# A new order of steps for a four-layer transformer kernel that runs on one core

### What is the reference?

```python
# layers 0, 2, 3 (16 heads of 16; MLP 1024); layer 2 scales its second norm, layer 3 also norms the context
mod = silu(cond) @ ada_w + ada_b                       # shift, scale, gate for both halves
xm = ln(x) * (1 + scale_a) + shift_a
x = x + gate_a * (attend(q(xm), k(xm), v(xm)) @ proj_w + proj_b)
x = x + (attend(q(ln(x)), k(context), v(context)) @ cp_w + cp_b)
xm = ln(x) * (1 + scale_m) + shift_m
x = x + gate_m * (gelu(xm @ fc1_w + fc1_b) @ fc2_w + fc2_b)
# layer 1
x = x + (attend(q(ada_ln(x)), k(ada_ln(context)), v(ada_ln(context))) @ Wp + bp)
```

### What was edited?

The four word lists are replaced: the plain turn, the turn with layer 1, the first turns and the last. Each step of each image is still there once; the buffers, the number of rings and the transfers are the same. In addition the load of a gate row waits for both halves of the layer's gate rows to be stored instead of one, and TensorE's wait for the identity matrix stands ahead of its program instead of ahead of the first step. A function decides from the order which products are cut into column tiles of 32 and which run on the full array (`in_column_tiles`): a group between two score units starts in the form of its first fixed step (transposes are full, value products are tiled) and changes at each fixed step of the other form. The first and last turns are cut here to their first and last lines.

```diff
 
 TURN = """
 F.S0 f.O1 f.PV3 E.H0
-F.S1 P.V E.RES E.H1 P.V.d
-F.S2 P.LN E.H2
-F.S3 E.H3 p.N P.gld A.PR F.X A.PR.d
-G.S0 F.M B.PR B.PR.d R.C
-G.S1 E.F20a E.F20b G.X
-F.T0 E.F20b.d R.N P.Q e.N G.M R.A
-F.T1 e.A p.A P.Q.d P.K F.PV0
-G.T0 c.NC P.RES F.PV1 P.K.d
-P.ld R.LN e.LN F.O0 R.RES G.O0
-G.T1 E.gld c.AC P.ST R.KV R.KV.d E.F21a G.O1 G.PV0
-F.T2 R.Q G.PV1
-F.T3 E.F21b E.F21b.d F.PV2 R.Q.d c.ld
+F.S1 E.H1 P.V
+F.S2 E.H2 P.LN P.V.d
+F.S3 A.PR A.PR.d F.X E.H3
+G.S0 F.M B.PR R.C B.PR.d
+G.S1 E.RES p.N c.ld G.X E.F20a E.F20b E.F20b.d
+F.T0 c.NC e.N e.A R.N P.K P.RES P.K.d G.M
+F.T1 F.PV0 P.gld P.Q P.Q.d
+G.T0 F.PV1 E.F21a R.A
+G.T1 R.LN F.O0 P.ST E.F21b e.LN c.AC E.F21b.d p.A
+F.T2 E.gld G.PV0 R.KV G.O0 R.KV.d G.O1 G.PV1
+F.T3 P.ld R.Q R.Q.d F.PV2 R.RES
 """.split()
 WITH_L1 = """
-F.S0 f.PV3 E.H0
-F.S1 1R.C P.V P.V.d P.LN
-F.S2 P.gld E.H1 f.O1 E.H2
-F.S3 F.X 1R.LN E.RES E.H3
-1G.S0 A.PR F.M A.PR.d
-1G.S1 1G.X B.PR E.F20a
-G.S0 E.F20b 1G.M B.PR.d
-G.S1 E.F21a
-1G.T0 1R.RES E.F20b.d P.Q e.N
-1G.T1 R.N e.A P.Q.d 1G.PV0 R.RES G.X 1G.O0 P.K
-F.T0 E.F21b 1G.PV1
-F.T1 G.M F.PV0 P.K.d R.A
-P.ld 1R.Q E.F21b.d
-G.T0 F.PV1 1G.O1 R.C p.N p.A 1R.KV 1R.Q.d F.O0
-G.T1 G.PV0 1R.KV.d G.O0 R.LN 1B.PR 1p.N 1p.NC
-F.T2 G.PV1 G.O1 R.Q E.gld R.Q.d P.RES
-F.T3 R.KV P.ST 1p.AC 1R.ld 1B.PR.d F.PV2 c.ld 1p.A R.KV.d e.LN
+P.ST
+1G.S0 P.ld 1R.ld 1R.RES E.H0 1R.C
+F.S0 P.V P.V.d P.LN R.C c.ld
+F.S1 f.PV3 E.H1
+F.S2 E.H2 E.H3 f.O1
+F.S3 E.RES F.X 1R.LN 1p.NC A.PR
+1G.S1 A.PR.d B.PR E.F20a B.PR.d 1G.X
+G.S0 1p.AC E.F20b F.M E.F20b.d 1G.M
+G.S1 P.K P.Q G.X P.K.d
+1G.T0 R.N P.Q.d E.F21a G.M p.N
+1G.T1 1G.PV0 e.N 1G.O0 1R.KV R.RES
+F.T0 1G.PV1 1G.O1 E.F21b
+F.T1 R.A F.PV0 1R.Q E.F21b.d e.A
+G.T0 P.gld 1p.N P.RES 1R.KV.d F.PV1 e.LN R.LN
+G.T1 G.PV0 R.KV 1R.Q.d F.O0
+F.T2 G.O0 G.PV1 R.Q G.O1 R.KV.d R.Q.d
+F.T3 p.A 1p.A F.PV2 1B.PR 1B.PR.d E.gld
 """.split()
 
 START = """
-W0.v Z0.ZT Z0.ZC P0.N P0.ld P0.A Z0.ZM Z0.ZX W0.cpb W0.proj Z0.ZL P0.LN Z0.ZA W0.raw Z1.ZL P2.ld W0.fc1 P0.Q
-P1.ld W0.self P0.Q.d Z1.ZA P0.K Z0.ZS0 P0.K.d Z1.ZC Z2.ZL Z2.ZA W0.cross P1.N Z0.ZG Z1.ZM Z1.ZX
-F0.S0 P1.A
-F0.S1 P0.V P0.V.d
-F0.S2 P1.LN Z0.ZS1 Z2.ZC
-F0.S3 Z2.ZG Z3.ZL Z2.ZS1 F0.X Z2.ZM Z2.ZX F0.M
-F0.T0 P2.N Z3.ZC R0.ld P1.Q Z3.ZA P1.Q.d F0.PV0
-F0.T1 P1.K Z2.ZS0
-F0.T2 P1.K.d Z3.ZM F0.PV1 P1.V
-F0.T3 P3.ld F0.PV2 F0.O0 Z3.ZG
...
+P0.N Z0.ZT P0.A P0.ld Z0.ZL Z0.ZC P0.LN Z0.ZM Z0.ZA Z0.ZX P0.K P0.Q P2.ld W0.raw W0.proj P0.V W0.v P1.ld P1.LN
+W0.self P1.N P0.K.d P1.A P0.V.d P0.Q.d P2.N P2.A Z0.ZG Z1.ZA P1.K
+F0.S0 P1.Q P1.K.d
+F0.S1 P1.Q.d Z0.ZS1 P2.LN
+F0.S2 P3.ld W0.fc1 P1.V
+F0.S3 R0.ld P1.V.d W0.fc2 Z2.ZA F0.X
+F1.S0 Z1.ZM
+F1.S1 Z1.ZL Z0.ZS0 F0.M
+F1.S2
+F0.T0 P2.K W0.cross
+F0.T1 Z2.ZL P3.N P0.RES P3.A R0.C Z1.ZC F0.PV0 P2.K.d
+F1.S3 P2.Q
+F0.T2 W0.v2 F0.PV1 P2.Q.d F1.X Z2.ZG F1.M P0.gld
+F0.T3 P5.ld R1.ld Z2.ZS0 W0.cpb F0.O0 Z2.ZM F0.PV2
...
+F2.T3 P2.gld R1.Q G0.O1 P2.RES F2.PV2 R1.Q.d
 """.split()
 TAIL = """
-P15.gld
-F15.S0 F14.PV3 F14.O1 E11.H0 P15.V
-F15.S1 P15.V.d E11.H1
-F15.S2 E11.H2
-F15.S3 A14.PR A14.PR.d F15.X E11.H3 F15.M
...
-G15.S0 B14.PR B14.PR.d E14.N
-G15.S1 E13.F20a E13.F20b E14.gld G15.X G15.M
-G15.T0 E14.LN E14.A
-G15.T1 P12.ST E13.F20b.d G15.PV0 E13.F21a G15.O0 E13.F21b G15.O1 G15.PV1 E14.H0 E14.H2 E14.H1 E14.H3
-E13.F21b.d B15.PR E15.gld E14.F20a B15.PR.d E15.N P13.ST E14.F21a E15.LN E14.F20b E14.RES E15.A E14.F21b
-E15.RES E15.H0 P15.ST E15.H1 E15.H2 E15.H3 E15.F20a E14.F20b.d E15.F21a E15.F20b P14.ST E15.F21b E14.F21b.d
-E15.F20b.d E15.F21b.d
+E12.gld
+F15.S0 E11.H0 E11.H1 R15.NC
+F15.S1 F14.PV3 E11.H2 F14.O1
+F15.S2 P15.V A14.PR P11.ST P15.V.d
+G13.S0 E11.H3 A14.PR.d
+F15.S3 B12.PR E11.RES E11.F20a R14.N B12.PR.d F15.X
+G13.S1 F15.M E11.F20b R14.C E11.F20b.d P15.gld
+F15.T0 E11.F21a G13.M
+F15.T1 F15.PV0 E12.N R14.KV
...
+G14.T1 E12.F21b.d G14.PV0 E13.A R15.KV R15.Q.d E13.H0 R15.KV.d G14.O0 E13.RES E13.H2 G14.PV1 G14.O1 E14.gld
+E13.H1
+G15.S0 E13.H3 B14.PR
+G15.S1 B14.PR.d G15.X E13.F20a E13.F20b P13.ST G15.M E15.gld E13.F21a
+G15.T0 E13.F21b E14.LN
+G15.T1 E13.F20b.d G15.PV0 E14.H0 E14.N E14.H1 E14.A G15.PV1 E14.H2 E13.F21b.d E14.H3 B15.PR E14.F20a E14.F21a
+G15.O0 G15.O1 E14.F20b E15.LN B15.PR.d E14.F21b E15.H0 E15.H2 E15.N E14.RES E15.H1 E15.H3 P15.ST E15.F21a
+E15.A E15.F20a E15.RES P14.ST E14.F20b.d E15.F20b E15.F21b E14.F21b.d E15.F20b.d E15.F21b.d
 """.split()
...
                     x_biased[r].wait_before(sp, m, n, len(gate_now[r]))
                     gated_ready["A" if r == "P" else "E"].wait_before(sp, m, n, len(gate_now[r]))
                     g = 0 if r == "P" else 2
-                    sp.wait_ge(gate_stored, 32 * FULL_BEFORE[m] + 8 * g + 16)
+                    sp.wait_ge(gate_stored, 32 * FULL_BEFORE[m] + 32)
...
 
+            pe.wait_ge(ident_ready, 1)
             for (r, m, step, n, here), tiles in zip(steps, in_column_tiles(steps)):
                 if here is not None:
...
                     in_score = (r, m, step, n)
                 if step == "ZT":
-                    pe.wait_ge(ident_ready, 1)
                     pe.wait_ge(silu_step, 4)
                     for k in range(KC):
                         last = transpose(ps[:, k * nb:(k + 1) * nb], cond[:, k * P:(k + 1) * P], nb)

```

More of the change, by code:

```diff
@@ new lines @@
+F0.S0 P1.Q P1.K.d
[10 more added lines that the diff above has]
+F0.T3 P5.ld R1.ld Z2.ZS0 W0.cpb F0.O0 Z2.ZM F0.PV2
+F1.T0 F0.PV3 F0.O1
+F1.T1 Z2.ZC Z3.ZA A0.PR A0.PR.d
+F2.S0 R0.KV R0.N
+F2.S1 R0.A Z1.ZX F1.PV0 F1.PV1 R0.KV.d
+F1.T2 R0.LN F1.O0 P4.ld
+F2.S2 R0.Q
+F2.S3 F2.X R0.Q.d P3.LN P2.V
@@ L115 @@
+F1.T3 P2.V.d F1.PV2 R0.RES F2.M
+F2.T0 Z2.ZS1 P4.N F1.PV3 P1.gld P3.Q F1.O1
+G0.S0 P1.RES R1.C A1.PR Z3.ZL P3.Q.d A1.PR.d
+G0.S1 Z3.ZM G0.X P4.A P3.K
+F2.T1 R1.N R1.A P3.K.d W0.cp F2.PV0 G0.M F2.O0 Z3.ZS0 Z3.ZG R2.ld Z3.ZS1
+G0.T0 F2.PV1 R1.LN Z2.ZX G0.O0 R1.RES
+G0.T1 G0.PV0 W1.l1 R1.KV
+F2.T2 R1.KV.d G0.PV1 Z3.ZC R3.ld Z3.ZX
+F2.T3 P2.gld R1.Q G0.O1 P2.RES F2.PV2 R1.Q.d
 """.split()
 TAIL = """
-P15.gld
-F15.S0 F14.PV3 F14.O1 E11.H0 P15.V
-F15.S1 P15.V.d E11.H1
-F15.S2 E11.H2
-F15.S3 A14.PR A14.PR.d F15.X E11.H3 F15.M
@@ L122 @@
[L122 to L132, removed]
@@ L133 @@
-G14.T0 R15.A R15.LN E13.A E13.LN G14.O0 R15.Q R15.Q.d
-G14.T1 G14.O1 G14.PV0 R15.KV E12.F21a G14.PV1 E13.H0 R15.KV.d E12.F21b E12.F21b.d E13.RES E13.H1 E13.H2
-E13.gld E13.H3
-G15.S0 B14.PR B14.PR.d E14.N
-G15.S1 E13.F20a E13.F20b E14.gld G15.X G15.M
-G15.T0 E14.LN E14.A
-G15.T1 P12.ST E13.F20b.d G15.PV0 E13.F21a G15.O0 E13.F21b G15.O1 G15.PV1 E14.H0 E14.H2 E14.H1 E14.H3
-E13.F21b.d B15.PR E15.gld E14.F20a B15.PR.d E15.N P13.ST E14.F21a E15.LN E14.F20b E14.RES E15.A E14.F21b
-E15.RES E15.H0 P15.ST E15.H1 E15.H2 E15.H3 E15.F20a E14.F20b.d E15.F21a E15.F20b P14.ST E15.F21b E14.F21b.d
@@ L142 @@
-E15.F20b.d E15.F21b.d
+E12.gld
[7 more added lines that the diff above has]
+F15.T1 F15.PV0 E12.N R14.KV
+G13.T0 F15.PV1 G13.X E11.F21b
+G13.T1 R14.A R14.KV.d G13.PV0 E12.A R14.LN E12.LN R15.AC
+F15.T2 G13.PV1 F15.O0 E11.F21b.d G13.O0 P15.RES G13.O1 R14.Q R14.Q.d
+F15.T3 E13.gld F15.PV2 E12.H1 E12.H0 F15.PV3 F15.O1 E12.H2
@@ new lines @@
+G14.S0 E12.H3 A15.PR E12.RES
+G14.S1 B13.PR G14.X A15.PR.d B13.PR.d P12.ST E12.F20a E12.F20b R15.N G14.M R14.RES E12.F21a E12.F21b R15.LN
+R15.C
+G14.T0 R15.Q E13.N R15.RES E12.F20b.d E13.LN R15.A
+G14.T1 E12.F21b.d G14.PV0 E13.A R15.KV R15.Q.d E13.H0 R15.KV.d G14.O0 E13.RES E13.H2 G14.PV1 G14.O1 E14.gld
[4 more added lines that the diff above has]
+G15.T1 E13.F20b.d G15.PV0 E14.H0 E14.N E14.H1 E14.A G15.PV1 E14.H2 E13.F21b.d E14.H3 B15.PR E14.F20a E14.F21a
```

### What does the profiler show before the change?

One profiled execution on the slowest core, in us unless ns is written; L12 is line 12 of the kernel. 1 busy time (PEld: TensorE's weight loads), 2 busy tenths in 40 slices (PEclk: granted clock), 3 DMA queues, 4 the chain that ended last, 5 costly groups with the idle time before them and its releaser, 6 DMA issues.

```text
span 2519.3 us, 93605 instructions
## 1 busy us (share of the span) xinstructions
PE 2420.9 (96%) x41410; PEld 1605.3 (64%) x41410; DVE 1857.7 (74%) x3532; ACT 1275.0 (51%) x1810; POOL 470.5 (19%) x510
## 2 busy tenths in 40 slices
PE   5789999999999999999999999999999999999998
PEld 3456666666666666666666666666666666666666
DVE  4767777777777777777777777777777677777752
ACT  1345545555555555555455555554555545545443
POOL 0111111211211221111121211211212212121121
PEclk8889999999999999999999999999999999999999
DMA  5422222222222223232122122132231222212211
GB/s 192 133 95 80 76 80 76 76 77 84 96 73 81 96 76 103 82 103 70 58 79 76 58 79 77 68 104 72 83 110 62 88 84 83 85 62 83 85 38 39
DMA packets 143670, 209.28 MB, mean 83 GB/s; under 512 B 14978, under 2 KB 75588, under 8 KB 143268
## 3 DMA queue, kind: packets, MB, share of 16 engines
q1 hardware_dynamic: 143268, 203.30, 23.4%
HBM read 58.34 MB, written 4.39 MB: 25 GB/s over the span
## 4 chain that ended last, share of the span: by engine, by line
PE 80%; DVE 14%; issue 3%; ACT 2%; DMA 0%; POOL 0%; SPq 0%; DVEq 0%; POOLq 0%; ACTq 0%
PE ring L1222 34%; PE o_acc L1382 11%; PE score L1329 10%; PE ring L1218 9%; PE score L1351 8%; DVE row_max_F L1010 6%; DVE row_max_G L1010 5%; PE ring L1176 4%; PE score L1356 3%; ACT probs L1149 2%; DVE o_norm L1037 0%; DVE o_turned L1032 0%; PE ring L1258 0%; DMA room<-in_L_xcond_Wss_kv_dram 0%; DMA gated<-in_cond_dram 0%
## 5 line engine op out<-in xcount | busy, mean ns | idle before, releaser
L1149 ACT ACTIVATE probs<-score 120x2048 f32<-120x2048 f32 (+1 forms) x320 | 601.9, 1881 | 384.8 <-PE score L1356 379.9
L1010 DVE TENSOR_REDUCE row_max_F<-score 128x8 f32<-128x2048 f32 x192 | 438.7, 2285 | 87.0 <-PE score L1329 84.9
L1010 DVE TENSOR_REDUCE row_max_G<-score 128x16 f32<-128x1920 f32 x128 | 276.2, 2158 | 113.4 <-PE score L1329 113.2
L1160 ACT ACTIVATE h_t<-ring,cols 128x256 f32<-128x256 f32 x384 | 161.0, 471 | 326.6 <-PE ring L1222 288.3
L1032 DVE STREAM_TRANSPOSE o_turned<-o_acc 128x512 f32<-128x512 f32 x224 | 160.0, 714 | 201.9 <-PE o_acc L1382 198.8
L1222 PE MATMUL ring<-w_fc,h_t 128*32 128x256 f32 x5184 | 306.6, 381 | 0.0
L1222 PE MATMUL ring<-x_t_E,w_fc 128*32 128x256 f32 x4640 | 273.5, 380 | 0.0
L1222 PEld LDWEIGHTS ring<-w_fc,h_t 128*32 128x32 f32 x5184 | 159.3, 110 | 105.0
L1222 PEld LDWEIGHTS ring<-x_t_E,w_fc 128*32 128x32 f32 x4640 | 146.1, 110 | 98.5
L1382 PE MATMUL o_acc<-probs,v_self 128*17 128x256 f32 x3072 | 205.0, 385 | 0.0
L825 POOL TENSOR_TENSOR x<-x,gated 128x256 f32<-128x256 f32 x96 | 70.7, 737 | 701.0 <-DVE gated L1064 701.0
(11 more groups left out here) (150 smaller groups left out, 4023.4 us busy)
## 6 DMA issues: line engine op xcount, KB each, us to landing
k_F<-k_parts SPq DMA_DIRECT2D x192, 256.0 KB, 2.6
q_G<-q_parts SPq DMA_DIRECT2D x128, 256.0 KB, 2.6
k_G<-k_parts SPq DMA_DIRECT2D x256, 120.0 KB, 2.5
q_F<-q_parts SPq DMA_DIRECT2D x96, 256.0 KB, 2.4
gate_now_P<-gate_rows SPq DMA_DIRECT2D x48, 256.0 KB, 3.2
gate_now_E<-gate_rows SPq DMA_DIRECT2D x48, 256.0 KB, 3.4
x<-in_x_dram SPq DMA_DIRECT2D x16, 256.0 KB, 3.2
out_dram<-x SPq DMA_DIRECT2D x16, 256.0 KB, 3.4
```

The source lines that it names most:

```text
L1010: nc.vector.tensor_reduce(dst, src, AX.X, ALU.max).then_inc(row_max_ready[r].sem, 1)
L1149: nc.scalar.activation(probs[v % 2][0:keys, :, :], score[0:keys, :].rearrange("p (h q) -> p h q", h=2 * GROUPS), ACT.Exp, scale=SCALE).the ...
L1160: last = nc.scalar.activation(h_t[:, c, :], ps[:, c % 2 * NT:(c % 2 + 1) * NT], ACT.Gelu_apprx_tanh, bias=col(m, "fc1", c))
```

### What were the times without the change?

| what | value |
|---|---|
| profiled execution, its time | 2521.09 us |
| its span | 2519.3 us |
| TensorE (PE) busy | 2420.9 us, 96% |
| VectorE (DVE) busy | 1857.7 us, 74% |
| ScalarE (ACT) busy | 1275.0 us, 51% |
| GpSimd (POOL) busy | 470.5 us, 19% |
| chain that ended last | PE 80%, DVE 14%, issue 3%, ACT 2% |
| mean granted TensorE clock | 0.986 |
| 0 to 200 us: PE busy, four stretches of 50 us | 24.74, 39.58, 39.45, 39.21 us |
| the same: granted clock | 0.83, 0.80, 0.86, 0.90 |
| 2400 to 2520 us: PE busy, 50 + 50 + 20 us | 46.55, 46.38, 13.67 us |

### What was expected?

The prediction took TensorE to bound the kernel nearly everywhere, with only the opening having much idle time. Its terms summed as 2520.5 - 12 - 9 - 4 = 2495.5 us, forecast as 2496 us with a range of 2474 to 2515.

### Faster or slower?

Faster: a run takes 2.5% less time than it did.

The kernel after takes 2459.16 us (2457.38 to 2461.51 in 4 runs) against 2521.59 us beside it: ratio 0.9754, 95% interval [0.9738, 0.9771], 62 us less. The profiled execution's span is 2457.7 us against 2519.3. The forecast was 2496 us, with a range of 2474 to 2515.

What follows compares the result with a forecast made beforehand.

Steps and rivals of the forecast that it cites:

- waits in the turns with layer 1: Turns with layer 1: TensorE's waits cost about 19 us over 1,050 us; two thirds, 12 us, would be won.
- fewer changes between column tiles and the full array: Groups of plain turns and turns with layer 1: 82 changes of tile form at 0.11 us, 9 us won.
- the two ends: Opening and last turns: 2 us from the opening and 1.7 us from the last turns, together 4 us won.
- score units back to back with nothing between them: Opening: the second image's score units start among the first's, but with nothing between some, so only 2 us won.
- three quarter products instead of two: Last turns: three quarter products instead of two cover the last image's norm, 1.7 us won.
- all 34 waits of a score unit for a row maximum: Layer 1's attention: largest wait row, 7.0 us; the gap between its two units holds only one projection and two transposes.
- the thin gap that the prediction named: New order: some gaps remain thin, among them H0 with the context's transposes; no size of its own.
- The premise that they can win nothing from waits: Plain turns: TensorE is busy 49.90 of 50 us and products stay, so waits can give nothing.
- The way to the other side: VectorE's delayed work and rings held longer add 1 us to each of 44 turns, about 2535 us; slower had chance 0.10.
- the other two terms: Fewer changes of tile form inside groups, 9 us, and the opening with the last turns, 4 us.

### Why was the prediction wrong in size and right in sign?

**What was said and what came.** The prediction forecast 2496 us, a gain of 25 us; measured were 2459 us, a gain of 62. Its terms were 12 us from waits in the turns with layer 1, 9 us from fewer changes between column tiles and the full array, and 4 us from the two ends. The main cause of the 62 us is that TensorE, which bounds the kernel, waits less and stands at its lower clock for less time, above all at the two ends and in the turns with layer 1: its idle time fell from 98.4 to 62.9 us and its busy time for the same products from 2420.9 to 2394.8. With one word list replaced at a time the kernel before gained 22 us by the first turns, 22 by the turn with layer 1, and 6 by the last turns (14 with the one load that they need). Inside the first turns the largest piece is the modulation of later layers, moved out of the opening: 13 to 17 us. The stretches, cut at equal work, measured 21.8 us in the first turns, 21.6 with layer 1, 6.5 in the plain turns and 11.7 in the last turns.

**The step that failed: the two ends at 4 us.** They gave 33.5 us, more than half of the result. The opening was priced at 2 us by one observation, that the new order has score units back to back with nothing between them. That is true, and TensorE still waits there for VectorE's row maxima: in the opening those waits on row_max_F and row_max_G are 16.3 us before and 13.9 after, 2.4 us less. The opening's other 19 us had no term. They lay in other waits, which could be read before, and in the clock:

```profile
PE ring L1258 <- DMA room<-in_L_xcond_Wss_kv_dram: 5.3, 1, 5.3
PE ring L1176 <- DVE x_t_E L922: 4.5, 3, 3.2
```

These are two of TensorE's waits of the kernel before in its first 135 us: for layer 1's modulation weights (none in after) and for rows that VectorE writes for the modulation's transposes (0.6 us in after). The old order has this work, which nothing needs for another 100 us, ahead of and among the first score units. With only these steps put back into the new kernel it took 2474.5 us, 17 us more by the ratios and 14.9 us more in the opening's stretch. That is the main cause of the opening's 22 us. Putting the second image's score units behind the first's cost 6 us, and the old order of the first transfers 3 us within the noise. The three together are more than 22 us, so they overlap; that they fill the same gaps is likely and not shown.

**A wait in the opening was priced once and is paid twice.** The prediction counted waits at the ends, and not the clock. Behind the idle stretches the granted clock stands at its lower level of 1.2 GHz, for instance at 0.50 from 28 to 40 us, where TensorE is busy for 3.94 of 12 us. Four lines of TensorE's timeline before:

```profile
33.04 1.93 PE L1258 MATMUL ring<-room,silu_t 128*32 128x256 f32 x16 [5.28 <-DMA room<-in_L_xcond_Wss_kv_dram]
...
39.81 1.23 PE L1329 MATMUL score<-k_F,q_F 32*128 32x256 f32 x16 [2.40 <-DVE row_max_F L1010]
40.97 3.09 PE L1222 MATMUL ring<-w_v,x_t_P 128*32 128x256 f32 x32
43.98 0.75 PE L1329 MATMUL score<-k_F,q_F 32*128 32x256 f32 x16
```

The first score units take 1.16 us to the next start (40.97 - 39.81) and the product 3.01 us (43.98 - 40.97), where 0.67 and 1.75 us are usual in the plain turns. In the opening the mean granted clock rose from 0.83 to 0.93, and of the 21.8 us there 12.9 were idle time and 8.9 busy time.

The Trainium skill, in "TensorE: Matmul & The Clock Gate", part 1 (The HAM clock gate), says that the idle array's default is 1.2 GHz and that activity releases the throttle; the trace agrees: the first large group of products (16 matmuls, queries and keys) takes 6.48 us in after, and a group of that size at 149.65 us takes 3.72. It also says that the number of slow matmuls varies from run to run; the trace agrees, as that first group took 5.38 us in the kernel with the modulation put back, where all TensorE's work ahead of it is the same. So a difference of 1 us in the opening can be chance.

**The last turns.** The one term named there, three quarter products instead of two ahead of the last image's norm, was priced at 1.7 us; from the last projection to the end it measured (2519.3 - 2488.94) - (2457.7 - 2428.58) = 1.2 us. The rest, some 10 us, had no term. It lay in waits spread over the last turns and in the clock behind them: TensorE's waits on other engines there sum to 10.5 us in 14 places before, 3.3 us of them for three norms, and to 2.6 us in 3 places after. The costliest place, in windows of the kernel before:

```profile
2440.00:2445.00 5.00, 2.57 (x33) 2.18 (x34) 3.37 (x8) 2.65 (x4) 2.75 (x3) 0.79 0.00 0
2445.00:2450.00 5.00, 5.00 (x37) 3.67 (x40) 0.00 (x0) 1.86 (x4) 0.00 (x0) 0.52 0.00 0
```

TensorE waits there for the turned row maxima (0.57 us) and for two norms (1.13 and 0.94 us), and the clock halves behind them: 0.66 over these 10 us is 6.8 us at the lower level. With the last turns replaced alone the kernel gained only 6 us, because the old plain turn asks for the last context so late that VectorE stands 5.39 us for it. With that one load also moved it gained 14 us, and the last stretch measured 129.5 us against 142.3.

**The turns with layer 1: right in kind, a little low.** The prediction gave 12 us of waits and 3 x 19 x 0.11 = 6 us of changes of form, 18 us together; with the turn with layer 1 replaced alone the kernel gained 22 us (2499.54 us). A full turn went from 59.12 to 57.85 us, of which 0.70 us is idle time (58.13 and 57.56 us busy) and 0.57 us busy time. The idle time of the stretch fell by 12.7 us.

The waits themselves were read wrong in part. The prediction gave all 34 waits of a score unit for a row maximum (7.0 us) to the two units of layer 1's attention. There are two such waits in a full turn, 0.19 us each, and only the first is layer 1's:

```profile
1022.78 1.11 PE L1329 MATMUL score<-k_G,q_G 32*128 32x120 f32 x32 [0.19 <-DVE row_max_G L1010]
```

The second stands between the two units of the other cross-attention. Behind them comes a third, 0.40 us, as a single product (F21a) fills the gap ahead of the first exponential unit. The prediction named no row of it, though over 200 to 1250 us it costs nearly as much as the 34 together:

```profile
PE score L1351 <- DVE row_max_G L1010: 6.4, 16, 0.4
```

In the new turn two products (K and Q) stand in that gap, and a product with the turned maxima of two attentions stands between the other cross-attention's units; both waits are gone. The one that remains is the thin gap that the prediction named, H0 with the context's transposes:

```profile
504.59 1.99 PE L1216 MATMUL ring<-x_t_E,w_fc 128*128 128x256 f32 x8
506.42 0.37 PE L1174 MATMUL ring<-ident,x_hat_C 120*128 120x120 f32 x2
506.99 0.74 PE L1327 MATMUL score<-k_F,q_F 32*128 32x256 f32 x16 [0.20 <-DVE row_max_G L1008]
```

So 0.58 of the turn's 0.70 us of idle time are these waits.

**The changes of form: the count was right, the price was not shown.** 0.11 us was read where a transpose follows a value product. With a change added inside 126 groups of the new kernel its time rose by 5.6 us, 0.04 to 0.06 us each, since a group that starts on the full array pays at its start instead. At that price 82 changes are 3 to 5 us, and not 9. The Trainium skill, in "TensorEngine Tiling (Array Packing)", Key Properties, says that changing the tiling mode drains TensorE; the trace agrees, with about 0.1 us at a border. The turns' busy time fell by 8.9 + 4.5 = 13.4 us, more than the 9 us forecast, and no run divides it into changes of form and the rest: that stays open. That the forecast lies between the two does not confirm it.

**The plain turns.** The premise that they can win nothing from waits was nearly right: their idle time fell by 2.0 us of the 6.5. A usual turn went from 45.37 to 45.18 us. That list was not run by itself.

**The way to the other side** (new waits of 1 us in each of 44 turns from VectorE's delayed work and from rings held longer, 2535 us) did not come: idle time fell in all four stretches. Its sum was also off: 2520.5 + 44 less the 13 us of the other two terms is 2551 us.

### What carries over to other kernels?

When a pipeline's order changes as a whole, cut both traces, or the trace before and the new order, where the same work begins, and price every stretch by its own waits; plain turns that are 99.8% busy say nothing of the ends, where here 12% of the time before (291.5 of 2519.3 us) held more than half of the gain. Work that nothing needs soon, such as later layers' modulation, should stand where TensorE has something else to do, above all in the opening, where waits were also paid in clock: 8.9 us of busy time beside 12.9 us of idle time. And a segment of an order can need a load that its neighbour issues: the last turns alone gained 6 us, with one word of the turn before them moved 14.

### What did the runs show of the hardware?

The clock halved without any long wait: in the kernel before, TensorE was busy for 2.57 of the 5 us from 2440, its longest single wait in them was 1.13 us, and the granted clock went to 0.79 and then to 0.52. A query product there took 2448.50 - 2444.94 = 3.56 us, while a product of the same size behind a score unit in the new plain turn takes 1.83 us:

```profile
2442.46 0.66 PE L1176 MATMUL ring<-ident,x_hat_R 128*128 128x128 f32 x4 [1.13 <-DVE x_hat_R L865]
2444.06 1.09 PE L1176 MATMUL ring<-ident,x_hat_E 128*128 128x128 f32 x4 [0.94 <-DVE x_hat_E L865]
2444.94 3.62 PE L1218 MATMUL ring<-x_t_R,w_q 128*128 128x256 f32 x8
2448.50 0.79 PE L1351 MATMUL score<-q_G,k_G 32*120 32x256 f32 x8
```

The granted clock of the rows doesn't show the first slow products. In the kernel before it is 1.00 for the whole of the first 24 us, in which TensorE's group of 16 matmuls takes 6.28 us from 17.64 us on; the same size of group takes 3.72 us later. So the mean clock of an opening understates its time at the lower level, here in both kernels.

A change of tile form costs about 0.1 us (1.83 against 1.73 us for a full product, 1.86 against 1.75 for a tiled one), and one more inside a group only 0.04 to 0.06 us where the group would otherwise have begun with it.
